# Two counts for the set-up loads, feats loads spread out, tile outputs scaled later, GpSimd's bias sum moved, the first pixel pair ahead of the query projection

## The diff under test

The loads of the set-up are counted on two semaphores, one for those that the first computations read and one for router and expert vectors. VectorE sums two quarters of image 0 before it waits for the set-up loads, and the other two after the weight folding. The first two feats loads of image 1 are issued directly after image 0, the others after 8, 11 and 14 splits; the sums of steps 4 to 7 stand inside image 0. In the image pipeline two score-weight products and the first pixel pair take another place in TensorE's order. In the expert part ScalarE scales a tile's output one iteration later and ahead of the high half of hidden 2, and GpSimd's bias sum and scatter stand later in its order, the sum behind a wait for the low half of the next tile's hidden 1.

```diff
...
 
-        setup_loads = sem("setup_loads")
+        setup_loads, late_loads = sem("setup_loads"), sem("late_loads")
         raw_loaded = [sem(f"raw_weight_loaded{i}") for i in range(RAW_SLOTS)]
...
                     (WF[:, :, :], halves_of(wfinal_t)), (ident[:, :], ident_in),
-                    (sel_q, sel_in[:, 0]), (sel_k, sel_in[:, 1]), (RW1[:, :, :], halves_of(rw1)),
+                    (sel_q, sel_in[:, 0]), (sel_k, sel_in[:, 1]),
                 ]
...
                     load_quarter(0, q)
+                sp.dma_start(RW1[:, :, :], halves_of(rw1)).then_inc(late_loads, 16)
+                for k in range(2):
+                    sp.dma_start(XF[:, k, :], x_img[1, :, k % CH, k // CH * QP:(k // CH + 1) * QP]).then_inc(feats_loaded[k], 16)
                 for i in range(RAW_SLOTS):
...
 
-                load_feats(0, 1, range(0, 2))
                 move_splits(range(0, SPLITS))
                 load_feats(0, 1, range(2, 4))
-                move_splits(range(SPLITS, SPLITS + 4))
+                move_splits(range(SPLITS, SPLITS + 3))
                 load_feats(0, 1, range(4, 6))
-                move_splits(range(SPLITS + 4, 3 * E6))
+                move_splits(range(SPLITS + 3, SPLITS + 6))
                 load_feats(0, 1, range(6, FEATS))
+                move_splits(range(SPLITS + 6, 3 * E6))
                 load_quarter(1, 0)
...
 
-            SETUP_LOADS = 16 * (16 + 4 + len(VECS) + 1 + 2 * CH)
+            SETUP_LOADS, LATE_LOADS = 16 * (10 + 6 + len(VECS)), 16 * (1 + 3 + 1 + 2 * CH)
 
...
                     if B: turn_h0(a)
-                    if T: make_g(t, range(2, 4))
-                    if T: make_g(t, range(4, 5))
+                    if T: make_g(t, range(2, 6))
                     if B: attn_gate(a)
-                    if T: make_g(t, range(5, 6))
                     if B: turn_n(a)
                     if T: make_g(t, range(6, 8))
+                    if T: turn_pair(t, 0)
                     if B: attn_q(a)
...
                         if T:
-                            turn_pair(t, p)
+                            if p: turn_pair(t, p)
                             if p: score_pair(t, p - 1)
...
                     (pb_raw, vecs[PB, :].partition_broadcast(P)), (bf_row[:, :], vecs[BFINAL, :].partition_broadcast(P)),
+                ]
+                late = [
                     (RW2[:, :], rw2), (RB2[:, :], rb2.partition_broadcast(P)),
...
                         act.dma_start(dst, src).then_inc(setup_loads, 16)
+                    for dst, src in late:
+                        act.dma_start(dst, src).then_inc(late_loads, 16)
                     act.dma_start(RB1[:, :], rb1.rearrange("(p o) -> p o", o=1),
-                                  allow_slow_non_contiguous=True).then_inc(setup_loads, 16)
+                                  allow_slow_non_contiguous=True).then_inc(late_loads, 16)
                     for n, b in enumerate((eb1, eb2)):
...
                             act.dma_start(B12[:, n * CH + m, :], b[:, m * P:(m + 1) * P].rearrange("e p -> p e"),
-                                          allow_slow_non_contiguous=True).then_inc(setup_loads, 16)
+                                          allow_slow_non_contiguous=True).then_inc(late_loads, 16)
                 act.wait_ge(setup_done, 1)
...
 
+                def sum_first(quarters):
+                    for q in quarters:
+                        dve.wait_ge(x_loaded[q], 16)
+                        for c in range(CH):
+                            dve.tensor_reduce(R[:, c, q * LPQ:(q + 1) * LPQ], X[:, c, q * QP:(q + 1) * QP].rearrange(
+                                "p (l n) -> p l n", n=N2), AX.X, ALU.add).then_inc(feats_summed, 1)
+
+                sum_first(range(0, 2))
                 dve.wait_ge(setup_loads, SETUP_LOADS)
...
                     dve.tensor_scalar(WA[:, c, :], raw_wqkv[:, c, :], vcol[:, GAMMA, c:c + 1], None, ALU.mult).then_inc(su_v, 1)
+                sum_first(range(2, QUARTERS))
                 SU_P = 2 * CH + 4 * CH + 2 * CH + 2 * HEADS + CH * CH
-                for q in range(QUARTERS):
-                    dve.wait_ge(x_loaded[q], 16)
-                    for c in range(CH):
-                        dve.tensor_reduce(R[:, c, q * LPQ:(q + 1) * LPQ], X[:, c, q * QP:(q + 1) * QP].rearrange(
-                            "p (l n) -> p l n", n=N2), AX.X, ALU.add).then_inc(feats_summed, 1)
                 dve.wait_ge(su_p, SU_P)
...
                 dve.wait_ge(su_v, n)
+                dve.wait_ge(late_loads, LATE_LOADS)
                 dve.nop().then_inc(setup_done, 1)
...
 
-                def image(t, a, r, more=True, after=True):
+                def image(t, a, r, more=True, after=True, in_loop=(6, 7)):
                     T, B, ROUTE = t is not None, a is not None, r is not None
...
                             if p == 14: take_probs(t, 0)
-                            if more and p in (6, 7): sum_feats(t + 1, range(p, p + 1))
+                            if more and p in in_loop:
+                                k = FEATS - len(in_loop) + in_loop.index(p)
+                                sum_feats(t + 1, range(k, k + 1))
                         if B:
...
 
+                sum_feats(1, range(0, 2))
                 stats_r(0)
                 norm_q(0)
-                sum_feats(1, range(0, 3))
+                sum_feats(1, range(2, 3))
                 q_low(0)
...
                 take_qs(0, 1)
-                sum_feats(1, range(4, 5))
                 take_qs(0, 3)
-                sum_feats(1, range(5, 6))
-                image(0, None, None)
+                image(0, None, None, in_loop=(1, 2, 6, 7))
                 image(1, 0, None)
...
                 rows_high(0)
-                for i in range(TILES + 2):
+                for i in range(TILES + 3):
                     if i < TILES: hidden1(i)
                     if i + 1 < TILES: rows_high(i + 1)
+                    if 0 <= i - 3 < TILES: scale_y(i - 3)
                     if 0 <= i - 1 < TILES: hidden2_high(i - 1)
-                    if 0 <= i - 2 < TILES: scale_y(i - 2)
 
...
                     slot = i % ROW_SLOTS
+                    pool.wait_ge(a1_split, CH * min(i + 2, TILES))
                     pool.wait_ge(tok_loaded[slot], 16 * (i // ROW_SLOTS + 1))
...
 
-                for i in range(TILES + 1):
-                    if i < TILES: add_bias3(i)
-                    if i >= 1: put(i - 1)
+                for i in range(TILES + 3):
+                    if 0 <= i - 1 < TILES: add_bias3(i - 1)
+                    if 0 <= i - 3 < TILES: put(i - 3)
 
...
```

## The computation

```python
# tokenizer: 256 tokens an image, 16 pixels each
reduce_feats = x.mean over the 16 pixels                     # (32, 256, 256)
q  = _ln(reduce_feats) @ Wq.T ; k, v = split(_ln(pixels) @ Wkv.T)
attn = softmax(q * scale . k)  over the 16 pixels, 8 heads
h0 = reduce_feats + (attn . v) @ proj_w.T + proj_b
# attention among the 256 tokens of an image, gated, 8 heads
q, k, v = split(layernorm(h0) @ W_qkv.T)
out = softmax(q.k)^T-weighted v * sigmoid(h0 @ W_gate.T + b_gate)
h1 = _layernorm(h0 + h0 + out @ W_final.T + b_final)
# six experts, the best two for each token
rh = relu(h1 @ router_w1 + router_b1); top 2 of softmax(rh @ router_w2 + router_b2)
expert_out = relu(relu(h1 @ w1 + b1) @ w2 + b2) @ w3 + b3    # for each chosen expert
h = _layernorm(h1 + weighted sum of the two)
```

## The kernel as it stood

| | before |
|---|---|
| median of 3 runs | 2911.94 us |
| profiled execution, its own time | 2901.84 us |
| its span | 2899.7 us |
| mean granted TensorE clock | 0.969 of full speed |
| PE busy | 2561.4 us (88%) |
| DVE busy | 2164.0 us (75%) |
| ACT busy | 1441.0 us (50%) |
| POOL busy | 1299.8 us (45%) |
| DMA | mean 167 GB/s |

### Profiler output for the unedited kernel

The page is one execution under the profiler, slowest core; times in us unless marked ns, Lnnn a source line. Parts: engine busy times, 40 slices in busy tenths (PEclk is TensorE's granted clock), DMA queues, the critical chain, the costliest instruction groups (busy, mean ns, idle before and its releaser), DMA issues. The chain is left out here.

```text
span 2899.7 us, 60954 instructions
## 1 busy us (share of the span) xinstructions
PE 2561.4 (88%) x19420; PEld 2298.6 (79%) x19420; DVE 2164.0 (75%) x5313; ACT 1441.0 (50%) x3197; POOL 1299.8 (45%) x1954
## 2 busy tenths in 40 slices
PE   2699999999999999999999999999999985999970
PEld 2688888888888888888888888888888864877760
DVE  3578777777777777777777777777777655777765
ACT  0355555555555555555555555555555533555554
POOL 2534444444444444444444444444444432666665
PEclk8799999999999999999999999999999997999995
DMA  6744444444444444444444444444445305778758
GB/s 218 246 173 154 150 148 150 149 150 146 146 146 146 146 146 146 146 146 146 146 146 146 146 146 146 146 146 147 147 148 180 123 9 164 269 269 268 265 191 347
DMA packets 158413, 484.78 MB, mean 167 GB/s; under 512 B 24224, under 2 KB 63648, under 8 KB 154016
## 3 DMA queue, kind: packets, MB, share of 16 engines
q1 hardware_dynamic: 129744, 438.11, 43.9%
q0 software_dynamic: 13248, 36.72, 3.3%
q10 hardware_dynamic: 15344, 9.00, 1.0%
HBM read 428.69 MB, written 110.76 MB: 186 GB/s over the span
## 5 line engine op out<-in xcount | busy, mean ns | idle before, releaser
L729 ACT ACTIVATE score_weights_or_pooled<-bank 128x512 f32<-128x512 f32 x448 | 354.6, 836 | 434.6 <-PE bank L539 384.4
L509 PE MATMUL bank<-score_weights_or_pooled,x_image 128*128 128x64 f32 x4096 | 512.8, 270 | 0.0
L509 PEld LDWEIGHTS bank<-score_weights_or_pooled,x_image 128*128 128x128 f32 x4096 | 498.0, 193 | 0.0
L539 PEld LDWEIGHTS bank<-attn_spread,x_turned 128*128 128x128 f32 x4096 | 471.8, 192 | 15.4 <-issue 7.0
L539 PE MATMUL bank<-attn_spread,x_turned 128*128 128x64 f32 x4096 | 476.5, 274 | 0.3 <-POOL attn_spread L1343 0.3
L1035 DVE BATCH_NORM_STATS2 bn_pixels<-x_turned 128x6 f32<-128x256 f32 x1024 | 379.8, 416 | 114.9 <-ACT x_turned L729 100.9
L729 ACT ACTIVATE x_turned<-bank 128x512 f32<-128x512 f32 x512 | 305.4, 597 | 290.1 <-PE bank L495 289.1
L932 DVE TENSOR_REDUCE feats<-feats_pixels 128x64 f32<-128x1024 f32 x248 | 300.5, 1212 | 120.0 <-DMA feats_pixels<-in_x 120.0
L495 PE MATMUL bank<-ident,x_image 128*128 128x128 f32 x2048 | 311.1, 275 | 0.2 <-ACT score_weights_or_pooled L729 0.2
L842 ACT ACTIVATE attn_exp<-bank,minus_max 128x256 f32<-128x256 f32 x512 | 237.7, 471 | 127.2 <-DVE minus_max L1099 127.1
L1343 POOL TENSOR_TENSOR attn_spread<-attn_scaled,pixel_token_mask 128x512 f32<-128x512 f32 x128 | 165.3, 1311 | 262.5 <-DVE attn_scaled L1073 262.5
(11 more groups left out here) (265 smaller groups left out, 5222.5 us busy)
## 6 DMA issues: line engine op xcount, KB each, us to landing
x_image<-in_x SPq DMA_DIRECT2D x128, 1024.0 KB, 8.2
feats_pixels<-in_x SPq DMA_DIRECT2D x248, 512.0 KB, 4.2
layer_weights<-expert_weights_split SPq DMA_DIRECT2D x111, 512.0 KB, 6.2
rows_by_expert<-spare_rows SPq DMA_DIRECT2D x206, 264.0 KB, 5.0
rows<-rows_by_expert SPq DMA_DIRECT2D x37, 528.0 KB, 7.0
sums<-expert_sums SPq DMA_DIRECT2D x8, 2048.0 KB, 23.3
expert_weights_split<-q_masked SPq DMA_DIRECT2D x18, 512.0 KB, 3.4
out_dram<-sums ACTq DMA_DIRECT2D x8, 1024.0 KB, 5.6
```

The costliest lines, as they stand in the source:

```text
L509: last = mm(banks[2 + q % 2][:, (g % GPQ) * SH:(g % GPQ + 1) * SH], pixels(c, g), G[:, c, g * LPG:(g + 1) * LPG, :], start=(c == 0), stop= ...
L539: last = mm(banks[i % 2][:, (g % GPQ) * SH:(g % GPQ + 1) * SH], XT[:, g, c * P:(c + 1) * P], A[:, g, :, :], start=True, stop=True)
L729: return act.activation(out, in_, ACT.Copy)
```

## On the chip

Run time went down by 2.4%.

| | before | changed |
|---|---|---|
| median | 2912.79 us (4 runs, 2899.74 to 2926.89) | 2842.10 us (4 runs, 2834.43 to 2856.94) |
| ratio, 95% interval | | 0.9758 (0.9721 to 0.9796) |
| profiled execution, its span | 2901.84, 2899.7 us | 2856.94, 2854.9 us |

A forecast was written before the change was run, and what follows sets the result against it. TensorE was taken to bound images and expert tiles, a chain through loads, VectorE and GpSimd the start. Terms 35 + 14 + 26 = 75 us off 2911.9 gave 2837 us, expected between 2812 and 2866.

The forecast's parts named there:

- The tiles' term: Expert tiles: TensorE's pauses of up to 0.9 us at layer 1 go in most of 37 tiles, 26 us less.
- scaling an iteration later waits for nothing, so 0.85 us go: Expert tiles: ScalarE's output scaling, moved an iteration later, no longer waits for VectorE; 0.85 us less in most of 37 tiles.
- denser transfers: Expert tiles: transfers per tile come closer together, so the gain from 0.85 us in most of 37 tiles was taken as 26.
- The start's term: Start: earlier set-up, splits and query normalization save 32 us before image 0, plus most of 4.17 us in it: about 35.
- and most of the 4.17 us: Image 0: most of a 4.17 us wait inside it goes too, raising the start's 32 us to about 35.
- The images' term: Image pipeline: a first pixel pair of about 0.45 us fills the wait for turned normalized tokens; 14 us in 31 images.
- the product moved ahead of the gate only shifts idle time: Image pipeline: moving this product in TensorE's order only shifts idle time; no gain was counted for it.
- The way to the other side: Expert tiles: GpSimd's bias sum and scatter delay each tile 2.5 us, 93 us, for 2956 us; slower by over 1%: 0.02.

## Review

### Why the prediction was right in the total and wrong in two of its three terms

The main cause of the outcome is in the expert tiles, 38.5 of the 70.7 us: GpSimd's sum of rows and third bias no longer runs beside a VectorE subtraction whose two inputs lie in SBUF (the on-chip memory that both engines read). Before, that subtraction took 1184 ns in the mean, twice a tile, and 716 ns once the sum was moved; with the sum cut to 32 of 256 columns, in its old place, it took 689 ns and the stretch of the tiles fell from 401.2 to 362.9 us.

By the Trainium skill, page "SBUF — State Buffer", section "Who interferes with whom", "a DVE instruction with two SBUF inputs contends with a GpSimd instruction that reads SBUF", and one with at most one SBUF input does not, outside the modes that use two ports. The trace agrees on both: the two-input subtraction took 468 ns more in the mean beside the sum, and the operation ahead of it, which reads a bank of PSUM (the memory that TensorE writes), takes 743 ns beside the sum of 2.4 us and 742 ns with the sum cut to 0.47 us. A copy in the set-up, with one input in SBUF, took 1.37 us beside a split of GpSimd and 0.43 us without one; no row shows in which mode it ran.

**The tiles' term, predicted 26 us, measured 38.5.** The prediction blamed ScalarE's order: the next rows' high half stands behind hidden 1, and that behind an output scaling that waits for VectorE. That chain is in the trace (ScalarE waits 2.46 us for VectorE's output sum ahead of the scaling), but its root, the slow subtraction, was not seen, and the step "scaling an iteration later waits for nothing, so 0.85 us go" failed. With ScalarE's new order alone the kernel took 2916.93 us against 2910.44 (ratio 1.0027), and TensorE waited for the next rows' load instead, 24.9 us in 18 tiles. GpSimd's sum then fell on another two-input operation of VectorE, which took 2.67 us in the mean instead of 0.17; and the sum, which SyncE's loads follow, stood behind a scatter that waited for ScalarE's later output. Which of these two kept the tiles slow stays open. GpSimd's move alone took 32.9 us off the tiles (the kernel 2878.95 us, ratio 0.9880), and with it ScalarE's order added 5.6. The 5 or so us taken off the term for denser transfers did not come up either: the DMA share rose from 0.78 to 0.87, and only the first tiles waited for rows. The prediction treated GpSimd's move only as a risk; it was the gain. The row of the kernel before that would have told it is the subtraction's mean of 1184 ns beside 693 ns for the same operation on the same shape at hidden 1.

**The start's term, predicted 35 us, measured 11.2.** Up to the first pixel pair 25.4 us went (32 were forecast). Set-up could begin at 26.3 and not 23 us, since a small load of ScalarE's queue landed only then. Query normalization began at 57.0 and not 52: GpSimd had finished its eight splits at 52.1, as forecast, but its root then waited for VectorE's statistics, and VectorE had needed 15.7 us for set-up work that took 10.6 us while GpSimd was idle. The prediction had no price for running the two side by side. The step that failed outright is "and most of the 4.17 us" of the wait inside image 0. It became 8.68 us: two of the feats loads stand between the stores of the split weights and wait for sums that the change put inside image 0, GpSimd waits for those stores, and its roots for the pixels' scores stand behind all the splits. After that wait the granted clock was 0.50 from 100 to 130 us, with TensorE 28 of 30 us busy, and 14.2 of the 25.4 us were given back. With these loads issued after all stores, and two sums later, the wait was 2.61 us and image 1 came 17.0 us earlier in the profile; the wait is 6.1 us of that, and most of the rest is clock, 0.72 from 90 to 100 us and 0.94 or more from 100 us on. The clock's share is uncertain, as it varies between executions: in five profiles of kernels with the start of before, image 1 began at 140.4 to 147.9 us. Against them the 11.2 us could be 11 to 18.

**The images' term, predicted 14 us, held.** The period fell from 71.15 to 70.70 us, 0.45 x 31 = 14 us; the first pixel pair fills a wait that ScalarE paces. With the pair alone put back the period was 71.13. That the product moved ahead of the gate only shifts idle time held too: with the pair put back and this product left ahead, the gate's wait was gone and the period still as before, and the score-weight products waited 16.5 us instead of 5.0.

**The sum.** Measured parts are 11.2 + 14 + 38.5 = 64 us, inside the 59 to 81 us of the interval; predicted were 35 + 14 + 26 = 75. Start and tiles were off by 24 and 12.5 us in opposite directions, so that the sum was 11 us too high, and the medians differ by 7 us more than the parts. That 2837 us came within about 5 us of 2842.1 is luck. The way to the other side, in which GpSimd's sum behind hidden 1 adds 2.5 us a tile, did not come up: TensorE was busy 240 of 240 us from 2460 to 2700 us.

### What to carry to other kernels

When an operation takes longer in one place than the same operation on the same shape elsewhere, look at what GpSimd does at that moment before reading any chain of waits: here 0.47 us on one VectorE operation set the pace of every tile, and the waits were recorded two engines further on. When work is moved inside a stage to shorten the start, follow the queue that feeds it: a load that waits for the moved sum also holds back each store behind it. And an idle gap of TensorE costs more than its length where the clock falls after it; by how much differed between executions here, so such a gain is better read from several profiles than from one.

### What the runs showed of the hardware that was not expected

- A VectorE operation on 128x4 elements with its inputs in SBUF took 2671 ns in the mean beside a 2.4 us GpSimd sum, against 166 ns in the kernel before. In the rows read it ends within 0.1 us of the sum, so a very small operation can be held up for nearly the whole of a long one.
- The granted clock fell to about half after each of four gaps of TensorE in image 0, and how long it stayed there did not follow the gap's length. After 8.68 us it read 0.50 for 30 us, although TensorE was busy 10.00 of 10 us in two of these windows. After 3.61 us (the kernel with the short sum) it read 0.50 for 30 us as well, after 4.17 us at the same place of the same start 0.53 and then 0.96, and after 2.61 us 0.72 and then 0.94. The rows do not show why.
- Late in the images, one execution of the changed kernel showed 0.53 and 0.57 in two windows, with TensorE over 90% busy, and the stretch took 17 us more than before. The same 16 us appear in single profiles of two kernels with the image code of before (219.0 us against 202.7), so it does not come from the change. Runs of one kernel can differ by this much: the four of the changed kernel spread over 22 us.
